# Setting the steps of two graph layers further apart, with one layer's plain rows moved beside the node map

**Profile.** How to read it: one execution, slowest core, us unless ns; L and a number is a source line. 1 busy time by engine, 2 the same in 40 slices (tenths; PEclk the granted TensorE clock), 3 DMA queues, 4 the chain that set the end, 5 groups by cost and what they waited for, 6 DMA issues and landing times. The chain is left out here.

```text
span 6893.3 us, 77793 instructions
## 1 busy us (share of the span) xinstructions
PE 3566.9 (52%) x16603; PEld 2720.8 (39%) x16603; DVE 4669.3 (68%) x13844; ACT 2952.7 (43%) x6882; POOL 3901.2 (57%) x3680
## 2 busy tenths in 40 slices
PE   2444444344444543333336775666666777765553
PEld 1333333243444443333335554434343333335443
DVE  5667766544445655555545665888887999878886
ACT  2666666233333543333335564333331222127776
POOL 4777777677777313333326664555554555535666
PEclk8666666666676666666668997787777888887776
DMA  3666666344333544333338996777775777759997
GB/s 102 231 232 235 242 232 225 84 110 111 121 122 129 156 141 122 121 119 119 119 108 241 271 266 192 233 229 233 232 229 212 248 258 248 248 210 337 343 342 263
DMA packets 921239, 1381.73 MB, mean 200 GB/s; under 512 B 169925, under 2 KB 678936, under 8 KB 889573
## 3 DMA queue, kind: packets, MB, share of 16 engines
q1 hardware_dynamic: 521623, 762.15, 34.9%
q10 hardware_dynamic: 270104, 388.88, 15.5%
q0 software_dynamic: 129440, 229.94, 11.5%
HBM read 762.31 MB, written 624.94 MB: 201 GB/s over the span
## 5 line engine op out<-in xcount | busy, mean ns | idle before, releaser
L472 POOL DMA_INDIRECT rows_src_dst<-in_x,idx x800 | 857.6, 1072 | 298.2 <-issue 253.9
L127 ACT ACTIVATE x<-x,ln_nbias,ln_rstd 128x128 f32<-128x128 f32 x2352 | 936.0, 481 | 102.9 <-DVE ln_nbias L123 102.9
L1107 POOL DMA_INDIRECT rows<-x,gi x400 | 398.4, 996 | 863.6 <-DVE gi L1135 750.9
L760 PE MATMUL products<-x 128*128 128x129 f32 x1568 | 353.8, 415 | 838.9 <-ACT x L127 838.9
L1868 POOL DMA_INDIRECT rows<-x_g,gi x400 | 492.6, 1232 | 485.6 <-DVE gi L1894 350.4
L1655 POOL DMA_INDIRECT rows<-x_g,gi x400 | 493.9, 1235 | 435.7 <-DVE gi L1689 277.9
L760 PEld LDWEIGHTS products<-x 128*128 128x128 f32 x1568 | 327.1, 318 | 861.7 <-ACT x L127 861.7
L112 ACT ACTIVATE ln_std<-ln_var,eps 128x8 f32<-128x8 f32 (+1 forms) x444 | 135.6, 305 | 1153.2 <-DVE ln_var L107 1115.5
L607 PE MATMUL pst<-ident,x 128*128 128x128 f32 x784 | 218.1, 434 | 659.0 <-ACT x L127 659.0
L1273 POOL DMA_INDIRECT rows<-x,gi x400 | 401.4, 1003 | 248.5 <-DVE gi L1320 130.8
L127 ACT ACTIVATE x<-y,ln_nbias,ln_rstd 128x128 f32<-128x128 f32 x1200 | 477.8, 483 | 141.2 <-DVE ln_nbias L123 141.2
(11 more groups left out here) (355 smaller groups left out, 10440.8 us busy)
## 6 DMA issues: line engine op xcount, KB each, us to landing
masks<-sort_masks SPq DMA_DIRECT2D x100, 1024.0 KB
x<-x ACTq DMA_DIRECT2D x98, 1024.0 KB, 4.5
x_g<-x ACTq DMA_DIRECT2D x148, 512.0 KB, 5.6
x<-x ACTq DMA_DIRECT2D x100, 512.0 KB
own<-own SPq DMA_DIRECT2D x100, 512.0 KB, 3.1
held<-held_masks SPq DMA_DIRECT2D x100, 512.0 KB
x<-x SPq DMA_DIRECT2D x98, 512.0 KB, 3.2
x_g<-zeros SPq DMA_DIRECT2D x49, 1024.0 KB
```

The costliest lines, as they stand in the source:

```text
L127: return self.nc.scalar.activation(out, src, ACT.Identity, bias=self.nbias[:, k:k + 1], scale=self.rstd[:, k:k + 1])
L472: pool.indirect_dma_start(out=g[b][:, s, k, :], out_offset=None, in_=x[:, :], in_offset=bass.IndirectOffsetOnAxis(ap=idx[b][:, s, k:k + 1] ...
L760: ins = self.nc.tensor.matmul(self.psg[:], self.x3[b][:, k, 0:D], self.x3[b][:, k, :], start=begins and k == 0, stop=ends and k == W - 1)
L1107: pool.indirect_dma_start(out=g[b][:, k, :], out_offset=None, in_=T1[:, :], in_offset=bass.IndirectOffsetOnAxis(ap=gi[b][:, k:k + 1], axis=0),
```

**Starting point.**

- time, median of three runs: 6883.56 us
- the profiled execution's own time: 6895.45 us
- its span: 6893.3 us
- busy: TensorE matmul / VectorE / ScalarE / GpSimd: 3566.9 / 4669.3 / 2952.7 / 3901.2 us
- the granted TensorE clock, mean of the span: 0.735 of full speed
- DMA: 1381.73 MB, mean 200 GB/s
- gathers of the first rows (L472), GpSimd busy + idle before: 857.6 + 298.2 us
- gathers of the neighbour means (L1107): 398.4 + 863.6 us
- gathers of the gated sums (L1273): 401.4 + 248.5 us
- gathers of the first / second sorts (L1655 / L1868): 493.9 + 435.7 / 492.6 + 485.6 us

**Reference program.**

```python
def attention(x):                       # layer 0
    logits = (x @ head_w + head_b)[src] + (x @ tail_w + tail_b)[dst] + rel_w[etype]
    ex = jnp.exp(logits - segment_max(logits, dst)[dst])
    a = ex / segment_sum(ex, dst)[dst]
    return segment_sum(a[:, None] * x[src], dst)

def neighbour_mean(x):                  # layer 1
    h = segment_sum(x[src], dst) / jnp.maximum(deg, 1.0)[:, None]
    return x @ W_self + h @ W_neigh + b

def gated(x):                           # layer 2
    return segment_sum((x @ W)[src] * (edge_attr @ edge_w), dst) + b

x = layernorm(x + attention(x))
x = layernorm(x + neighbour_mean(x))
x = layernorm(x + gated(x))
x = layernorm(x + sort_conv_twice(x))   # layer 3
```

**Change tried.** Attention phase: the product of a slot row with `W_self + 1` moves from two batches behind to three, its stores to four; it has two banks in PSUM instead of one; normalising is put two batches behind and its two halves stand between the two copies of the turned rows; one-hots are made one batch ahead. All 98 plain half-groups run at the end of this phase, with a buffer of their own for the biased rows (`xm`); the waits for the store and for the products move from VectorE to ScalarE. Neighbour-mean phase: no plain rows; carry, product and statistics stand one batch behind the sums, normalising two. In five phases the loop of gathers is written out, with the indices read straight from the tables (`rows3`, twice `gmap3`, is new), and VectorE's index copies go away.

```diff
 class PlainLayer:
+        self.xm = [env.sb(ctx, f"x2_biased{b}", [P, W, D]) for b in range(2)]
     def add(self, dve, m, i, b):
-        wait_past(dve, self.stored[b], 16 * i)
-        wait_past(dve, self.multiplied, m - 1)
-        nc.vector.tensor_tensor(self.x3[b][:, :, 0:D], self.xb[b][:], self.bias[:].unsqueeze(1).to_broadcast([P, W, D]),
+        wait_past(dve, self.normed, m - 1)
+        nc.vector.tensor_tensor(self.xm[b][:], self.xb[b][:], self.bias[:].unsqueeze(1).to_broadcast([P, W, D]),
                                 ALU.add).then_inc(self.biased, 1)
...
-    def put(self, act, m, b):
+    def put(self, act, m, i, b):
         act.wait_ge(self.ln.ready, m + 1)
+        wait_past(act, self.stored[b], 16 * i)
+        wait_past(act, self.multiplied, m - 1)
         for k in range(W):
-            ins = self.ln.scaled(self.x3[b][:, k, 0:D], self.x3[b][:, k, 0:D], k)
+            ins = self.ln.scaled(self.x3[b][:, k, 0:D], self.xm[b][:, k, :], k)
...
 def attention_phase(...):
-    ET = early // 2
+    ET = NA // HG // 2
...
-        psy = env.ps(ctx, "psy", [P, HALF, D])
+        psy = [env.ps(ctx, "psy", [P, HALF, D]), seg.bank]
...
+        def third(i, b):
+            return not isinstance(i, int) or 2 * i + b >= 3
...  # sync
                         sp.dma_start(flat(s0[b][:]), edge_rows[1][bass.ds(s * P, P), :]).then_inc(dst_loaded[b], 16)
-                        if not first:
-                            store_own(s - 2, b)
+                        if not (isinstance(i, int) and i < 2):
+                            store_own(s - 4, b)
...  # vector
-                        bt.onehots(dve, s, b)
                         if behind:
-                            bt.carry(dve, s - 1, 1 - b)
-                            finish(s - 1, i - 1 + b, 1 - b)
-                        if not first:
-                            own(s - 2, i - 1, b)
+                            bt.carry(dve, n - 1, 1 - b)
+                        if not (last and b == 1):
+                            bt.onehots(dve, n + 1, 1 - b)
                         if behind:
-                            ln.factors(dve, s - 1)
+                            finish(n - 1, i - 1 + b, 1 - b)
+                        if third(i, b):
+                            own(n - 3, i - 2 + b, 1 - b)
+                        if behind:
+                            ln.factors(dve, n - 1)
...  # scalar
-                        bt.take(act, s, b)
+                        for h in range(2):
+                            if third(i, b):
+                                turn(n - 3, h)
+                            if not first:
+                                put(n - 2, i - 1, b, h)
+                        if not (first and b == 0):
+                            ln.root(act, n - 1, t["eps"])
+                        bt.take(act, n, b)
                         if not first:
-                            turn(s - 2)
-                        if behind:
-                            ln.root(act, s - 1, t["eps"])
-                            put(s - 1, i - 1 + b, 1 - b)
-                            store(s - 1, 1 - b)
+                            store(n - 2, b)
...  # tensor
+                        if third(i, b):
+                            turn(n - 3, 1 - b, 0)
+                        if not (first and b == 0):
+                            give_back(n - 1, 1 - b)
+                        if third(i, b):
+                            turn(n - 3, 1 - b, 1)
                         pe.wait_ge(arrived[b], 16 * (i + 1))
-                        bt.sums(pe, s, b, g[b])
-                        if not (first and b == 0):
-                            give_back(s - 1, 1 - b)
-                        if not first:
-                            own(s - 2, b)
+                        bt.sums(pe, n, b, g[b])
+                        if third(i, b):
+                            project(n - 3, 0)
+                            project(n - 3, 1)
...
 def neighbour_mean_phase(...):
...  # gpsimd; the other gather phases alike
-                def body(i, first, last):
-                    for b in range(2):
-                        n = 2 * i + b
-                        pool.wait_ge(idx_ready, n + 1)
-                        wait_past(pool, bt.summed, 2 * (n - 1))
-                        pool.sem_inc(begun, 1)
-                        for k in range(K):
...
-                                in_offset=bass.IndirectOffsetOnAxis(ap=gi[b][:, k:k + 1], axis=0),
...
-                rounds(pool, IT, body, peeled=2)
+                for n in range(NB):
+                    b = n % 2
+                    wait_past(pool, bt.summed, 2 * (n - 1))
+                    for k in range(K):
+                        j = n * K + k
...
+                            in_offset=bass.IndirectOffsetOnAxis(ap=t["gmap"][:, j:j + 1], axis=0),
...  # vector
                         n = 2 * i + b
-                        bt.carry(dve, n, b)
+                        behind = not (first and b == 0)
+                        if behind:
+                            bt.carry(dve, n - 1, 1 - b)
                         if not (last and b == 1):
                             bt.onehots(dve, n + 1, 1 - b)
-                        if not last:
-                            indices(n + 2, i + 1, b)
...
-                        if not last:
-                            pl.add(dve, n, i, b)
-                        ln.factors(dve, n)
-                        if not last:
-                            pl.factors(dve, n, b)
+                        if behind:
+                            finish(n - 1, i - 1 + b, 1 - b)
+                        if behind:
+                            ln.factors(dve, n - 1)
...  # tensor
+                        if not (first and b == 0):
+                            project(n - 1, 1 - b)
                         pe.wait_ge(arrived[b], 16 * K * (i + 1))
                         bt.sums(pe, n, b, g[b])
-                        if not (first and b == 0) and not (last and b == 1):
-                            pl.multiply(pe, n - 1, 1 - b, first and b == 1, last)
-                        pe.wait_ge(bt.carried, n + 1)
...  # scalar
+                        if not first:
+                            put(n - 2, i - 1, b)
+                        if behind:
+                            ln.root(act, n - 1, t["eps"])
                         bt.take(act, n, b)
...
+                        if not first:
+                            store(n - 2, b)
```

More of the change, by code:

```diff
@@ L945, in _ @@
                 finish(NB - 1, IT - 1, 1)
+                own(NB - 3, IT - 2, 1)
+                ln.factors(dve, NB - 1)
                 own(NB - 2, IT - 1, 0)
-                ln.factors(dve, NB - 1)
                 own(NB - 1, IT - 1, 1)
@@ L967, in _, with put, turn @@
                 nc.scalar.activation(ex[:], lg[:], ACT.Exp).then_inc(expd, 1)
[L969 to L973, removed]
-                        ins = ln.scaled(o[b][:, k, :], y[b][:, k, :], k)
[L975 to L980, removed]
+                def put(n, i, b, h):
+                    if h == 0:
+                        act.wait_ge(ln.ready, n + 1)
+                        wait_past(act, x1_stored[b], 16 * i)
+                        wait_past(act, turned, 2 * (n - 1))
+                    for k in range(h * HALF, (h + 1) * HALF):
+                        ins = ln.scaled(o[b][:, k, :], y[b][:, k, :], k)
+                    if h == 1:
+                        ins.then_inc(normed, 1)
+                def turn(n, h):
+                    act.wait_ge(turned, 2 * n + h + 1)
+                    wait_past(act, product, 2 * (n - 1) + h + 1)
+                    nc.scalar.copy(xt[h][:], pst[:]).then_inc(copied, 1)
                 def store(n, b):
@@ L987, in body @@
                     for b in range(2):
-                        s = 2 * i + b
-                        behind = not (first and b == 0)
-                        bt.take(act, s, b)
-                        if not first:
-                            turn(s - 2)
-                        if behind:
-                            ln.root(act, s - 1, t["eps"])
-                            put(s - 1, i - 1 + b, 1 - b)
-                            store(s - 1, 1 - b)
-                rounds(act, IT, body, peeled=2)
[L998 to L1002, removed]
+                        n = 2 * i + b
+                        for h in range(2):
[6 more added lines that the diff above has]
+                        bt.take(act, n, b)
+                        if not first:
+                            store(n - 2, b)
+                rounds(act, IT, body, peeled=2)
+                for n in (NB, NB + 1):
+                    for h in range(2):
+                        turn(n - 3, h)
+                        put(n - 2, IT - 1, n % 2, h)
+                    if n == NB:
+                        ln.root(act, NB - 1, t["eps"])
+                    store(n - 2, n % 2)
+                for h in range(2):
+                    turn(NB - 1, h)
```

(145 more changed lines are left out.)

188 lines of the change are left out of this document (62 added, 126 removed).

**Estimate beforehand.** The prediction took one chain of hand-overs per batch to bound the attention and neighbour-mean loops. Gains of 160 us (attention phase), about 540 (neighbour means) and perhaps 45 (later phases) sum to 745, so 6140 us, range 6020 to 6320.

**Outcome.** The kernel now needs 10.4% less time.

The changed kernel takes 6169.19 us (median of four runs, 6165.02 to 6174.81) against 6883.7 us (median of four runs). The ratio is 0.8962, with a 95% interval from 0.8946 to 0.8977. The profiled execution has a span of 6173.0 us.

The account below looks back on a forecast made before the run.

Parts of the forecast that it names:

- The neighbour means gain 540 us: Neighbour-mean phase: GpSimd sets the pace at 11.2 us a batch instead of 22.5; 565 us saved less some 25 of filling.
- 25 us of filling: Neighbour-mean phase: some 25 us taken off the 565 us saved over 50 batches, leaving about 540 us.
- GpSimd idles there for indices that VectorE writes late: Neighbour-mean phase: of 22.5 us a batch, GpSimd idles 10.9 to 12.4 us for late indices; eight gathers need 10.4 us.
- one chain of hand-overs holds each batch: Attention sums and neighbour means: one chain of hand-overs per batch of 1,000 edges, not engine work or bandwidth, holds both loops.
- In the attention loop a load stands behind a store, and without that VectorE's work of 9 us and its hand-overs set 10.5 to 11 us a batch.: Attention loop: TensorE idles 6.70 us for the load behind a store; without that, some 18 us a batch becomes 10.5 to 11.
- The loop's end sets the start of the plain rows: Attention phase: 50 batches end near 1805 us, then come 98 plain half-groups instead of 50.
- A plain half-group takes 5.3 us instead of 6.6: End of attention phase: with their own buffer for biased rows, half-groups take 5.3 us instead of 6.6, ending near 2330 us.
- The map is a floor at 2315 us: Beside the attention phase: the map's two series of 400 transfers at about 1.36 us end near 2315 us, a floor.
- The later phases gain 45 us by earlier gathers: Phases after the neighbour means: earlier gathers give perhaps 45 us more.

**Why the amount came true, and where the reasons did not.**

The main cause is that the 48 plain half-groups left the neighbour-mean phase. With the rest of that phase put back as it was (index copies, looped gathers, all steps of a batch in one) and all other phases as changed, the kernel took 6173.2 us, against 6169.2 us for the whole change and 6883.7 us before. In the old loop ScalarE took a batch's sums 6.7 us after TensorE had formed them, behind the root for the plain rows. TensorE then had to multiply the plain rows before it could project the sums, and waited for ScalarE to normalise 16 tiles first: the projection began 9 us after its sums were ready, and a batch took 21.6 us (median). Without the rows the loop is shorter than the eight gathers, and GpSimd's 10.6 us a batch sets the pace.

The move pays in full only with the faster attention loop. With the attention loop of before, and all 98 half-groups behind it, the kernel took 6505.5 us: 378 of the 714 us come without the new loop, and 336 need it, since the plain rows then end 400 us after the map.

Step by step:

- *The neighbour means gain 540 us.* They gained 541.7 us (1088.4 to 546.6), and GpSimd at 1.3 us a gather is the new bound, as forecast. That the sum agrees within 2 us is partly luck. The forecast was 11.3 us a batch, from 22.5 to 11.2, less 25 us of filling. The batches went from 21.1 to 10.6 us on average, which is 516 us from the first to the last gather; the stretch from the last gather to the next phase, which the forecast did not have, became 26 us shorter (46.5 to 20.4).
- *GpSimd idles there for indices that VectorE writes late.* The wait ends with those copies, but they are not its cause. With the gathers written out and the index copies gone, but the plain rows kept, the kernel took 6852.7 us, a ratio of 0.9951, and the phase lost 6 us. GpSimd still idled, now until TensorE's sums (498.9 us, against 531.8 until the copies before). The copy had merely been the last link of the loop, and the waits showed only this link. The forecast took copies and plain rows away together, so its amount did not hang on which of them was the cause; its wider reading, that one chain of hand-overs holds each batch, held.
- *One batch apart.* The forecast did not price this staging by itself. Taken back alone, without the plain rows, it changed nothing: 6173.2 us, the phase 546.8 against 546.6 us.
- *In the attention loop a load stands behind a store, and without that VectorE's work of 9 us and its hand-overs set 10.5 to 11 us a batch.* With the whole old loop put back the kernel took 6505.5 us. The later store alone gave 6352.5 us and left TensorE waiting 4 us a batch for one-hots; one-hots a batch ahead as well gave 6195.5 us, at 11.6 us a batch. So the store was about half of the wait and the one-hots the other half, which the forecast did not name. The full change reached 8.5 us a batch, lower than forecast: VectorE's work is 7.8 us a batch and not 9 (busy for 361 of 390 us), with the DMA share at 1.00 and 244 GB/s. The forecast also left out TensorE's clock: the old loop with the later store and the one-hots ahead kept TensorE's matmuls busy for 8.0 us a batch at a granted clock of 0.79, the new loop for 6.1 us at 0.93. Which of these sets the 8.5 us was not tried.
- *The loop's end sets the start of the plain rows.* Missed. The loop ended near 1711 us and not at 1805, but the loads of the plain rows wait for the map's first series and began at 1772 us. The last 60 us that the loop gained bought nothing. With only the later store and the one-hots ahead the loop ended 150 us later, near 1860 us, and the phase was no more than 13 us longer.
- *A plain half-group takes 5.3 us instead of 6.6.* Between 1772 and 2289 us 98 of them took 5.28 us each. That their own buffer for the biased rows did it was not tried by itself.
- *The map is a floor at 2315 us.* It is the floor, and it set the end, but at 2370 us. Beside the plain rows a look-up took 1.51 us from start to start (133 of them between 1800 and 2000 us), after them 1.30 us. The phase ended 19 us later than forecast and gained 146 us, not 160. That it came so near is luck in part: in the forecast the plain rows end last (2330 us) and the map before them; here the plain rows ended at 2289 us, earlier than forecast, and VectorE then waited 82 us for the map.
- *The later phases gain 45 us by earlier gathers.* They gained 30 us, with an unforeseen loss in them: first sorts 45 and second sorts 10 us shorter, the gated sums 25 us longer.

The forecast of 6140 us was 29 us low.

The loss of the gated sums comes with the written-out gathers: alone they made that phase 660.3 us long, against 644.1 before and 669.6 with the whole change. The code of this phase is the same in all seven kernels with written-out gathers, and it took 660.3 to 673.3 us in them; the kernel before has one trace. How the gathers do it stays open. Windows of 500 us within this phase, of the kernel before, then of the run with the gathers alone (stretch, length, busy and count of TensorE's matmuls, its weight loads, VectorE, ScalarE and GpSimd, granted clock, DMA share, GB/s):

```profile
3700.00:4200.00 500.00, 356.87 (x2185) 281.55 (x2185) 333.35 (x1439) 295.28 (x659) 330.46 (x330) 0.94 0.93 266
```

```profile
3700.00:4200.00 500.00, 353.36 (x2091) 292.71 (x2091) 315.59 (x1335) 280.47 (x627) 313.24 (x315) 0.90 0.90 254
```

Fewer matmuls pass in the same time, at a lower granted clock. The waits moved as well: in 500 us of the phase TensorE's products waited 124.8 us for ScalarE's copies of the turned rows with the gathers alone (125.8 us with the whole change), where before the turning itself waited 70.4 us for gathers and the products 51.4 us. Which of clock and order came first was not tried.

**What to carry to other kernels.**

A wait that names a small copy as its end may only show the last link of a loop: ask what the copy itself stands behind in its engine's queue, and what would end the wait if the copy were gone. Side work that fills idle engines is only free if no queue holds it ahead of the loop's own next step; here 48 half-groups cost 528 us between the batches, while the whole set of 98, once the loop ahead of it was short enough, fitted beside the map with 82 us to spare. When a loop is shortened beside a longer series, find at once what the series gates: here its first half opened the plain rows and its second half closed the phase, so two edits to the loop gave all but 26 us of what its whole new staging gave.

**What the runs showed of the hardware.**

An indirect transfer is issued more slowly when VectorE adds two tiles from SBUF. The timeline of the kernel after, beside the plain rows:

```profile
1799.39 0.99 POOL L830 DMA_INDIRECT gmap<-node_map,gidx  x1 [0.31 <-issue]
...
1800.52 1.22 DVE L720 TENSOR_TENSOR x_biased<-x,bias 128x1024 f32<-128x1024 f32 x1
...
1800.69 1.92 POOL L830 DMA_INDIRECT gmap<-node_map,gidx  x1 [0.30 <-issue]
...
1802.91 1.00 POOL L830 DMA_INDIRECT gmap<-node_map,gidx  x1 [0.30 <-issue]
```

The look-up that begins during the 1.22 us sum takes 1.92 us instead of 1.00; those beside the statistics keep 1.00. Between 1800 and 2000 us 38 of 133 look-ups took more than 1.1 us, all of them begun during such a sum. Over the whole series 92 look-ups were stretched, by 60 us together, against 14 by 7 us in the kernel before; 46 in which the sum began after the look-up kept to 1.1 us or less. That is where the map's 48 us went (592 us instead of 544). The other input matters: in the attention loop of the kernel before 54 look-ups began during VectorE sums of 128x512 with one input in PSUM, and none took over 1.09 us. The Trainium skill (SBUF — State Buffer, section "Who interferes with whom") says that a VectorE instruction with two SBUF inputs contends with a GpSimd instruction that reads SBUF. The trace agrees: a look-up takes its indices from an SBUF tile, and it is the sum with two SBUF inputs that stretched it.

A DMA share of 1.00 did not stand for the highest rate: the attention loop filled it with 244 GB/s, its own-row stores landing in 8.2 us where they took 3.1 us in the loop of the kernel before, while the last phase moved 344 GB/s at a share of 0.99 (5600 to 5900 us). The map's small scatters, which run beside the loop, are not what filled it by their own packets: their queue had 2.2% of the share, the loads and stores of SyncE 74.2% and the stores of ScalarE 23.9%. What makes the difference in rate stays open.
